# A pack issued before a store, a copy before an exponential, and maxima before a subtraction, in a cross-attention and expert kernel

**Trace summary.** One profiled execution on the slowest core, in us unless ns is written; L12 is line 12 of the kernel. 1 busy time (PEld: TensorE's weight loads), 2 busy tenths in 40 slices (PEclk: granted clock), 3 DMA queues, 4 the chain that ended last, 5 costly groups with the idle time before them and its releaser, 6 DMA issues.

```text
span 1540.1 us, 39587 instructions
## 1 busy us (share of the span) xinstructions
PE 1428.5 (93%) x15438; PEld 1209.1 (79%) x15438; DVE 1189.3 (77%) x2880; ACT 865.5 (56%) x1450; POOL 424.7 (28%) x602
## 2 busy tenths in 40 slices
PE   6899899999999999999989999979999999999998
PEld 5688778888888888888877887767777777777776
DVE  4788788878887888788877887767777777777775
ACT  4566666676666667766766666653333334233332
POOL 3223222322232223222322232213222232322221
PEclk9999999999999999999999999999999999999999
DMA  7566555655566556556655565411212212121211
GB/s 183 125 172 173 165 139 158 164 163 139 153 166 166 140 160 169 158 148 166 176 135 139 160 164 162 111 57 56 83 56 71 67 59 80 56 83 56 77 62 41
DMA packets 150480, 190.89 MB, mean 124 GB/s; under 512 B 17631, under 2 KB 101146, under 8 KB 150298
## 3 DMA queue, kind: packets, MB, share of 16 engines
q1 hardware_dynamic: 150298, 188.38, 44.5%
HBM read 53.01 MB, written 33.55 MB: 56 GB/s over the span
## 4 chain that ended last, share of the span: by engine, by line
PE 80%; DVE 7%; issue 6%; ACT 5%; DMA 1%; SPq 0%; ACTq 0%; DVEq 0%
PE st_ps L1215 12%; PE s_ps L1197 12%; PE pp_ps L1076 9%; PE pv_ps L1024 8%; PE st_ps L1010 7%; PE s_ps L982 7%; PE pp_ps L1084 5%; DVE negmax L733 4%; PE pp_ps L1049 4%; PE pp_ps L1070 3%; PE pv_ps L1032 3%; PE pp_ps L1163 2%; ACT pT L640 1%; PE t_ps L1001 1%; PE s_ps L1204 1%
## 5 line engine op out<-in xcount | busy, mean ns | idle before, releaser
L589 ACT ACTIVATE pT<-st_ps 128x1024 f32<-128x1024 f32 x256 | 263.2, 1028 | 164.0 <-PE st_ps L1010 164.0
L733 DVE TENSOR_REDUCE negmax<-s_ps 128x8 f32<-128x1024 f32 x256 | 311.5, 1217 | 31.8 <-PE s_ps L982 31.4
L1215 PE MATMUL st_ps<-w_hi,q_packed 128*128 128x256 f32 x1024 | 217.1, 294 | 1.9 <-DVE q_packed L844 0.9
L982 PE MATMUL s_ps<-k_packed,q_packed 96*128 96x128 bf16 x2048 | 159.1, 221 | 50.5 <-issue 40.8
L1197 PE MATMUL s_ps<-k_packed,w_hi 128*128 128x512 f32 x512 | 171.4, 423 | 18.4 <-ACT pT L640 18.4
L982 PEld LDWEIGHTS s_ps<-k_packed,q_packed 96*128 96x128 bf16 x2048 | 130.7, 98 | 70.1 <-issue 47.6
L460 POOL TENSOR_TENSOR q_parts<-q,q_parts 128x1024 bf16<-128x1024 f32 x32 | 68.5, 2139 | 418.2 <-ACT q_parts L583 418.2
L1215 PEld LDWEIGHTS st_ps<-w_hi,q_packed 128*128 128x128 f32 x1024 | 168.1, 188 | 14.6 <-DVE q_packed L844 8.4
L632 ACT ACTIVATE offhotT<-pv_ps 96x512 bf16<-96x512 bf16 x31 | 18.4, 593 | 253.8 <-PE pv_ps L1184 253.8
L1010 PE MATMUL st_ps<-q_packed,k_packed 98*128 98x128 bf16 x2048 | 158.8, 220 | 0.2
L1215 PE MATMUL st_ps<-w_lo,q_packed 128*128 128x256 f32 x512 | 142.9, 279 | 0.0
(11 more groups left out here) (180 smaller groups left out, 3480.9 us busy)
## 6 DMA issues: line engine op xcount, KB each, us to landing
q_packed<-q_parts SPq DMA_DIRECT2D x192, 256.0 KB, 3.8
k_packed<-k_parts SPq DMA_DIRECT2D x192, 256.0 KB, 4.5
xin<-in_x_dram SPq DMA_DIRECT2D x32, 512.0 KB, 3.8
cin<-in_ctx_dram SPq DMA_DIRECT2D x32, 512.0 KB, 3.9
x_scratch<-xb SPq DMA_DIRECT2D x32, 512.0 KB, 4.7
xin<-x_scratch SPq DMA_DIRECT2D x32, 512.0 KB, 4.6
out_dram<-xb SPq DMA_DIRECT2D x32, 512.0 KB, 3.2
q_packed<-negmaxT SPq DMA_DIRECT2D x128, 8.0 KB
```

Of the source, the lines that this page charges most:

```text
L589: a.activation(pT[u % 2][:], st_ps[:], ACT.Exp, scale=DH ** -0.5).then_inc(s_exp, 1)
L733: v.tensor_reduce(own, s_ps[:].rearrange("p (h s) -> p h s", s=P), AX_X, ALU.max, negate=True).then_inc(s_red, 1)
L982: mm = t.matmul(s_ps[:, j * P:(j + 1) * P], packed[0][n % 2][0:KP, slot(m, j), tok], packed[1][n % 2][0:KP, slot(m, j), tok], start=True, ...
L1215: t.matmul(o, h[n % 2][:, m, tok].bitcast(F32R), w[:, m, :].bitcast(F32R), start=(m == 0 and k == 0), stop=False)
```

**Timings so far.**

| | before |
|---|---|
| median of 3 runs | 1547.18 us |
| the profiled execution | 1542.23 us, its span 1540.1 us |
| PE busy | 1428.5 us (93%) |
| DVE busy | 1189.3 us (77%) |
| ACT busy | 865.5 us (56%) |
| POOL busy | 424.7 us (28%) |
| granted TensorE clock, mean | 0.994 |
| exponential, ACT L589, x256 | mean 1.028 us |
| row maximum, DVE L733, x256 | mean 1.217 us |
| copy of xT_hi, ACT L553, in step 4 at 528.82 | 0.60 us |
| issue to landing, median: q pack, k pack, x2 store | 3.8, 4.5, 4.7 us |

**Reference program.**

```python
def reference(x, ctx, ...):
    # _layernorm(x) -> queries, ctx -> keys and values
    wq = (q @ wq_w.T + wq_b).reshape(b, t, H, DH)
    wk = (k @ wk_w.T + wk_b).reshape(b, t, H, DH)
    wv = (v @ wv_w.T + wv_b).reshape(b, t, H, DH)
    scores = jnp.einsum('bthd,bshd->bhts', wq, wk) / jnp.sqrt(jnp.float32(DH))
    probs = jax.nn.softmax(scores, axis=-1)
    attn = jnp.einsum('bhts,bshd->bthd', probs, wv)
    x = x + attn.reshape(b, t, d) @ wo_w.T + wo_b
    # x2 = this x; then, with xt = _layernorm(x2):
    top1 = jnp.argmax(xt @ Wg.T, axis=-1)
    # per expert e: out = gelu((xhat * s_e + b_e) @ w1 + bb1) @ w2 + bb2
    # y = y + (top1 == e) * out
    return x + y
```

**Change tried.** In SyncE's program the third part of k is packed before the store of x2 and not after it. In ScalarE's program the copy of item 0 (the first half of transposed x of the group two ahead) comes before the exponential of step 4 and not after it. In VectorE's program, in step 6, the maxima come first, then the subtraction that makes the low part of ctx (item 3), then the low part of the transposed attention; before, it was low part of attention, low part of ctx, maxima.

```diff
@@ SyncE, group(g)
                 load_max(g, 2)
                 if g < LAST:
                     pack(g + 1, 1, 1)
+                if g < LAST:
+                    pack(g + 1, 1, 2)
                 if g > 0:
                     store_x2(g - 1)
-                if g < LAST:
-                    pack(g + 1, 1, 2)
                 load_max(g, 3)
@@ ScalarE, group(n), step u
+                    if more2 and u == 4:
+                        item(n + 2, 0)
                     if more2 and u == 6:
                         item(n + 2, 3)
                     exp(n, u)
...
                     for ahead, k in SLICES[u]:
-                        if n + ahead <= LAST and k != 3:
+                        if n + ahead <= LAST and k not in (0, 3):
                             item(n + ahead, k)
@@ VectorE, group(n), step u
-                    if more2 and u == 6:
-                        rest_of_attn(*done)
-                        lower(n + 2, 3)
                     if done and u % 2 == 1:
                         norm(*done)
                     if later(n, u, 3):
                         maxima(*later(n, u, 3))
+                    if more2 and u == 6:
+                        lower(n + 2, 3)
+                        rest_of_attn(*done)
```

**After the run.** The edit saved 3.0% of the run time.

The kernel takes 1500.69 us, the median of 4 runs (1499.35 to 1501.95), against 1547.69 us in 4 runs of the kernel before (1544.44 to 1550.96). The ratio is 0.9696, with a 95% interval of 0.9673 to 0.9719: 44 to 51 us faster.

A forecast was written before the change was run, and what follows sets the result against it. In-order TensorE was taken to set the pace in the attention stage, with 55.8 us of idle time within reach. 1547.2 - 31 (pack wait) - 6 (maxima) = 1510 us; the prediction was 1512 us, range 1498 to 1534.

The forecast's parts named there:

- the two places of the gain: TensorE's idle spots in every group: before the next group's first scores, 40.8 us, and before the turning of the maxima, 15.0 us.
- The main cause: First scores wait for the last pack of k, issued behind the x2 store: 40.8 us over 31 times, 31 us kept.
- How the pack gains: Pack ahead of the store: issued 0.64 us sooner, no queueing behind 512 KB, together at least 1.3 us.
- What is kept of it: Three quarters of the first spot, 31 us, since ScalarE's exponential runs 0.60 us later, ending just where TensorE wants to write.
- The copy ahead of the exponential: ScalarE's copy of x moved first delays the exponential 0.60 us but frees VectorE's lowering and residual 0.8 us sooner.
- The maxima first: VectorE's maxima end about 2 us sooner, lowering and rest of attn 0.3 us and more later; 0.2 of 0.50 us kept, 6 us.
- The store's delay is harmless: The x2 store lands about 1 us later; GpSimd's residual and the load of x after it have several us of room.
- The sum: Kernel before less the two kept gains: 1547.2 - 31 - 6 = 1510 us.

**Why the prediction was right in its direction and its range, and what was mis-sized.**

The prediction was 1512 us (1498 to 1534), and 1500.69 us was measured. Its sum came to 1510 us, 37 us of gain, and 47 came. The direction, the range and the two places of the gain were right. Several sizes were off, and one step was wrong.

**The main cause.** The wait of TensorE for the last pack of k mostly ended: it fell from 40.8 to 7.9 us in total, and step 4 of a group from 5.19 to 4.10 us, 1.09 of the 1.32 us that a group gained. This needed two of the three moves. With only the pack moved ahead of the store the kernel took 1528.90 us against 1545.26, because 0.72 us per group came back in step 5. With ScalarE's copy moved too it took 1508.69 us, and VectorE's new order gave the rest, down to 1500.69. With the copy and the maxima moved but the pack behind the store, as before, it took 1529.06 us. So moving the pack is worth 16 us alone and 28 us in company, and the three moves have no separate worths that add up.

**How the pack gains: half right.** The prediction gave two reasons, an issue 0.64 us sooner and no queueing behind the 512 KB of the store, together at least 1.3 us. The second was nearly nothing: from issue to landing the last pack took 4.5 us before and 4.35 us after (medians over 30 groups), with the store issued right behind it. The first was larger than taken from one group: the pack had been issued 0.64 us after the store in 21 groups, but 1.1 to 1.7 us after it in the other 9, where SyncE's issue of the store itself took 1.1 to 1.6 us instead of 0.60; that is 0.87 us on average. Together about 1.0 us, which is why the wait has not wholly gone and 7.9 us of it are left.

**What is kept of it: mis-sized.** The prediction kept three quarters of the 40.8 us, 31 us, for fear that the exponential, 0.6 us later, would hold TensorE up. Steps 4 and 5 together lost 1.12 us a group, 35 us in 31 groups. The fear was right in kind and nearly nothing in size: in 10 of 30 groups TensorE's transposed scores started 0.14 us behind the end of the exponential, and up to 0.18 us later after the scores than the 0.44 us of the others. This shows in no list of waits. It cost nothing in nine of the ten, as steps 4 and 5 together took 6.11 us there, as they did in other groups without it. What was not kept is mostly the rest of the pack's own wait, in the 15 groups where the two steps took longer than 6.11 us.

**The copy ahead of the exponential: right, and more than it was said to be.** The prediction said that it frees VectorE's lowering and residual 0.8 us sooner, but counted it as a return on a cost. It is a condition of the gain. VectorE's idle time before that lowering was 1.46 us (median) before the change and with the pack moved alone, and 0.59 us after it. The chain of copy, lowering, residual and row maximum then set a least length of steps 4 and 5 together: 6.98 us with the pack moved alone (28 of 30 groups lay within 0.06 us of it), 6.11 us once the copy was moved too. Without the copy's move the kernel was 20 us slower.

**The maxima first: the size right, the reason in part wrong.** The prediction kept 0.2 of 0.50 us a group, 6 us, and put the loss down to the late lowering of ctx and the late rest of attn. Steps 6 and 7 together lost 0.23 us, and with VectorE's old order the kernel was 8 us slower. TensorE's output projection did come to wait for the lowering, 12.5 us over 29 times. But the new order alone makes it hardly late: with the pack behind the store, or with GpSimd's residual held back, the same order of VectorE gave a step 6 of 5.60 or 5.59 us against 6.12 before, the whole half microsecond. After the change step 6 took 5.82 us, and what took the rest is told next.

**The store's delay is harmless: wrong.** The prediction said that GpSimd's residual (the addition of the output bias to x, which waits for the x2 store) had several us of room. It had room with respect to its own consumers. But it moved from 0.63 us before the first scores of step 5 to 1.33 us behind them (medians). Of these 1.96 us about 0.84 are the later store, and 1.1 the shorter step 4, which the prediction did not count here. There it ran beside the two small VectorE operations that split a row maximum, which then took up to 0.74 us each instead of 0.17. In 11 groups they took over 1.0 us together, and step 6 there was 6.01 to 6.33 us. With the residual held back until the splits were done they took 0.17 us each in every group, and the kernel took 1495.05 us. So the side effect cost about 5.6 us by the medians and 8 us by the step lengths.

**The sum.** Of the 10 us that the gain exceeded its sum by, the traces account for 4: 41 us by the step lengths against 37. The rest is that the medians differ by more than the profiled executions do. Measured a second time, beside the experiments, the kernel before took 1545.26 us, and its single runs over both times spread from 1540 to 1551 us. Those 6 us stay unexplained, and they are smaller than this spread.

**What to carry to other kernels.**

Ask of a transfer that ends a wait not only what it queues behind but when it is issued: here the issue of another transfer ahead of it, 0.6 to 1.7 us, was the cost, and having the 512 KB behind it instead of ahead of it made its own time only 0.15 us shorter. When one wait of an in-order engine is taken away, look at once for the chain that ends just behind it (here copy, lowering, residual, transposes) and shorten it in the same change; alone, the move of the pack gave 16 us and paired with the copy 37 us. The chain shows as a length that two neighbouring steps never go below, however early the transfer lands. And when a transfer is put later, follow what it releases to where that now runs and what runs beside it, even where its own results have microseconds to spare.

**What the runs showed of the hardware.**

Two small VectorE operations on 128x8 elements, which take 0.17 us, were stretched while GpSimd added 128x256 operands. In one group after the change GpSimd's residual is four instructions of 0.73 us; by the trace the second starts at 516.51 and the third at 517.20, and they end at 517.24 and 517.92. The two splits of the row maximum start at 516.61 and 517.30 and end at 517.27 and 517.95, each with the GpSimd instruction that was running. In the kernel whose residual was held back a later split did the same: it started at 513.54 and ended at 513.97, and the residual ended at 513.94. The row maximum (1.21 us) and the subtractions that read PSUM (0.68 us) kept their times beside the same GpSimd work.

The Trainium skill, in "SBUF — State Buffer", section "SBUF: two separate sides", states that VectorE and GpSimd share a pair of ports as an exclusive lock, which a VectorE operation with two inputs in SBUF contends for against a GpSimd operation that reads SBUF, the later one waiting until the other's instruction ends. This case agrees: the splits have both inputs in SBUF, the subtractions one in PSUM, and the waits end with the GpSimd instruction to within 0.05 us.
